# A graph-attention kernel with its head, its part ends and its node-target scores rewritten

## The edit

The table row gets 4 more columns, the target scores, which come out of the same matmul as the features; `targets`, which was a matmul over all the part's nodes and a wide pick-up on VectorE, becomes a matmul on these columns with one small pick-up for the whole part (in the head for all 25 tiles). The turn of a part is a matmul per window of 32 columns with `eye_w` on windows that VectorE has multiplied by a head mask, and ScalarE takes a group of up to 3 tiles in one instruction. In the relation and result parts the matmul gives node rows at once. `vtab` is made by 12 summed compares for a page in place of 4 blocks of 4 columns. ScalarE clears `acc` in place of GpSimd. The relation indices and the residual's bias move behind the first 8 visits. The preparation of masks moves to the start of the head.

```diff
-RW = D + 1 + 2 * H
+AD = D + 1 + 2 * H
+RW = AD + H
...
-            for k in range(3):
-                pool.wait_ge(s_rows[k], 1)
-            pool.memset(acc[:], 0.0).then_inc(s_zero, 1)
...
-                rows = bank[:, 0:m * (D + H)].rearrange("p (t c) -> p t c", t=m)
+                rows = bank[:, 0:m * (D + 3 * H)].rearrange("p (t c) -> p t c", t=m)
                 act.copy(stage[:, t:t + m, 0:D], rows[:, :, 0:D])
-                act.activation(stage[:, t:t + m, D + 1:RW].rearrange("p t (u h) -> p t u h", u=2),
-                               rows[:, :, D:D + H].unsqueeze(2).to_broadcast([P, m, 2, H]), ACT.Copy, scale=SHRINK).then_inc(s_tu, 1)
+                act.activation(stage[:, t:t + m, D + 1:RW], rows[:, :, D:D + 3 * H], ACT.Copy,
+                               scale=SHRINK).then_inc(s_tu, 1)
...
+            for k in range(3):
+                act.wait_ge(s_rows[k], 1)
+            act.activation(acc[:], ident[:, 0:1].to_broadcast([P, NW * AW]), ACT.Copy, scale=0.0).then_inc(s_zero, 1)
...
-            def pick(l, m):
-
-                for t in range(T_AT[m], T_AT[m + 1]):
-                    i = t - T_AT[m]
-                    act.wait_ge(s_turned, l * NT + t + 1)
-                    for h in range(H):
-                        rows = slice(h * C, (h + 1) * C)
-                        s = ps_part[i % 2][rows, :].rearrange("p (w h n) -> p h w n", h=H, n=S)[:, h]
-                        o = (h_fm[rows, t * P:(t + 1) * P] if l < L else diag_t[rows, i * P:(i + 1) * P])
-                        o = o.rearrange("p (w n) -> p w n", n=S)
-                        if l < L:
-                            last = act.activation(o, s, ACT.Relu if l < L - 1 else ACT.Identity, bias=bias_gat[rows, l:l + 1])
-                        else:
-                            last = act.copy(o, s)
-                    last.then_inc(s_h, 1)
...
-                pick(l, m)
+                for n, t, k in groups_of(m):
+                    act.wait_ge(s_turned, l * 2 * PARTS + n + 1)
+                    act.activation(h_fm[:, t * P:(t + k) * P], ps_part[n % 2][:, 0:k * P], ACT.Relu,
+                                   bias=bias_gat[:, l:l + 1]).then_inc(s_h, 1)
...
-                pick(L - 1, m)
+
+                act.sqrt(warm[:, 1 + 2 * m:2 + 2 * m], warm[:, 0:1])
                 root(0, m)
+                act.activation(warm[:, 2 + 2 * m:3 + 2 * m], warm[:, 0:1], ACT.Exp)
...
-            def targets(n, bank):
-                t, m = GROUPS[n % (2 * PARTS)]
-                pe.matmul(bank[:, 0:m * P], lhsT=adx_now[:],
-                          rhs=h_fm[:, t * P:(t + m) * P], start=True, stop=True).then_inc(s_ad, 1)
+            def targets(n, k, bank):
+                pe.wait_ge(s_adx, n + 1)
+                pe.matmul(bank[:, 0:k * H * H], lhsT=lane_sel[:], rhs=ad_x[:, 0:k * H * H],
+                          start=True, stop=True).then_inc(s_ad, 1)
...
-            def turn_part(l, m):
-
-                for t in range(T_AT[m], T_AT[m + 1]):
-                    i = t - T_AT[m]
-                    pe.wait_ge(s_done, l * NT + t + 1)
-                    if i >= 2:
-                        pe.wait_ge(s_h, l * NT + t - 1)
-                    for k in range(H):
-                        last = pe.transpose(ps_part[i % 2][:, k * P:(k + 1) * P], acc_w[:, t * H + k, 0:D], ident[:])
+            def table_part(l, m):
+
+                first = (l + 1) * 2 * PARTS
+                if m >= 1:
+                    targets(l * PARTS + m, PART_TILES[m - 1], ps_part[1])
+                for n, t, k in groups_of(m):
+                    pe.wait_ge(s_done, l * 2 * PARTS + n + 1)
+                    for w in range(k * H):
+                        last = pe.matmul(ps_part[n % 2][:, w * W:(w + 1) * W], lhsT=acc_w[:, t * H + w, 0:D], rhs=eye_w[:],
+                                         start=True, stop=True)
                     last.then_inc(s_turned, 1)
-                pe.wait_ge(s_h, l * NT + T_AT[m + 1])
-
-            def table_part(l, m):
-
-                first = (l + 1) * 2 * PARTS
-                pe.wait_ge(s_adu, first + 2 * m)
-                turn_part(l, m)
                 for n, _, _ in groups_of(m):
+                    pe.wait_ge(s_h, l * 2 * PARTS + n + 1)
                     table_rows(first + n, ps_part[n % 2])
-                for n, _, _ in groups_of(m):
-                    pe.wait_ge(s_tu, first + n + 1)
-                    targets(first + n, ps_part[n % 2])
+                if m == PARTS - 1:
+                    targets(l * PARTS + PARTS, PART_TILES[m], ps_part[0])
+
+            def node_rows(o, t, sel, start):
+
+                for w in range(H):
+                    last = pe.matmul(o, lhsT=sel[:, (H - 1 - w) * W:(H - 1 - w) * W + P], rhs=acc_w[:, t * H + w, 0:D],
+                                     start=start and w == 0, stop=w == H - 1)
+                return last
 
             def relation_part(m):
 
                 pe.wait_ge(s_mu, 2 * T_AT[m])
-                turn_part(L - 1, m)
                 for n, t, k in groups_of(m):
+                    pe.wait_ge(s_done, (L - 1) * 2 * PARTS + n + 1)
                     for i in range(k):
-                        last = pe.transpose(ps_part[n % 2][:, i * P:(i + 1) * P], h_fm[:, (t + i) * P:(t + i + 1) * P], ident[:])
+                        last = node_rows(ps_part[n % 2][:, i * P:(i + 1) * P], t + i, sel_all, True)
...
-                turn_part(L, m)
+                pe.wait_ge(s_done, L * 2 * PARTS + m + 1)
                 for n, t, k in groups_of(m):
                     for i in range(k):
                         o = ps_part[n % 2][:, i * P:(i + 1) * P]
-                        at = (t + i - T_AT[m]) * P
                         pe.matmul(o, lhsT=h_fm[:, (t + i) * P:(t + i + 1) * P], rhs=loop_sb[:], start=True, stop=False)
-                        last = pe.matmul(o, lhsT=diag_t[:, at:at + P], rhs=ident[:], start=False, stop=True)
+                        last = node_rows(o, t + i, sel_one, False)
...
+            def targets_spread(t, k, n_rows):
+
+                dve.wait_ge(s_tu, n_rows)
+                dve.tensor_tensor(ad_x[:, 0:k * H * H].rearrange("p (t w h) -> p t w h", w=H, h=H),
+                                  stage[:, t:t + k, AD:RW].unsqueeze(2).to_broadcast([P, k, H, H]),
+                                  mask_w[:].unsqueeze(1).unsqueeze(3).to_broadcast([P, k, H, H]),
+                                  ALU.mult).then_inc(s_adx, 1)
+
+            def targets_taken(n, t, k, bank):
+
+                dve.wait_ge(s_ad, n + 1)
+                o, ad = picked[:, 0:k * H], picked_ad[:, 0:k * H]
+                dve.tensor_tensor(o, bank[:, 0:k * H * H].rearrange("p (w h) -> p w h", h=H),
+                                  head_m[:].unsqueeze(1).to_broadcast([P, k * H, H]), ALU.mult).then_inc(s_adu, 1)
+                dve.drain()
+                dve.tensor_reduce(ad, o, AX, ALU.add)
+                dve.drain()
+                for u in range(2):
+                    dve.tensor_copy(ad_q[lanes(u), by_column(t * H, (t + k) * H, u)].rearrange("p (w q) -> p w q", q=2),
+                                    ad[lanes(u)].unsqueeze(2).to_broadcast([HALF, k * H, 2]))
...
-                for q in range(0, ROW_Q, J):
-                    num = vnum[:, q:q + J]
-                    dve.tensor_tensor(vge, num.unsqueeze(2).to_broadcast([P, J, G]),
-                                      off.unsqueeze(1).to_broadcast([P, J, G]), ALU.is_ge)
-                    dve.drain()
-                    dve.tensor_tensor(vwt, vge, step_k.unsqueeze(1).to_broadcast([P, J, G]), ALU.mult)
-                    dve.drain()
-                    dve.tensor_scalar(vclip[:], num, float(Q_NONE), top[:], ALU.max, ALU.min)
-                    dve.tensor_reduce(vsum[:], vwt, AX, ALU.add)
-                    dve.drain()
-                    dve.tensor_tensor(vtab[:, bass.ds(b * ROW_Q + q, J)], vclip[:], vsum[:], ALU.add)
+                dve.tensor_scalar(vclip[:], vnum[:], float(Q_NONE), top[:], ALU.max, ALU.min)
+                for c in range(ROW_Q):
+                    dve.scalar_tensor_tensor(passed[c], off, vnum[:, c:c + 1], step_k, ALU.is_le, ALU.mult,
+                                             accum_out=vsum[:, c:c + 1])
+                dve.drain()
+                dve.tensor_tensor(vtab[:, bass.ds(b * ROW_Q, ROW_Q)], vclip[:], vsum[:], ALU.add)
...
-            def take_targets(n, bank):
-
-                t, m = GROUPS[n % (2 * PARTS)]
-                dve.wait_ge(s_ad, n + 1)
-                o, ad = picked[:, 0:m * H], picked_ad[:, 0:m * H]
-                dve.scalar_tensor_tensor(o, bank[:, 0:m * P].rearrange("p (w n) -> p w n", n=W),
-                                         4.0 * SHRINK, eye_w[:].unsqueeze(1).to_broadcast([P, m * H, W]),
-                                         ALU.mult, ALU.mult).then_inc(s_adu, 1)
-                dve.drain()
-                dve.tensor_reduce(ad, o, AX, ALU.add)
-                dve.drain()
```

(180 more changed lines are left out.)

25 lines of the change are left out of this document (7 added, 18 removed).

## The program it belongs to

```python
for i in range(3):
    xs = (h @ Ws[i]).reshape(N, 4, 32);  xd = (h @ Wd[i]).reshape(N, 4, 32)
    e = leaky_relu(sum(xs * a_s)[src] + sum(xd * a_d)[dst], 0.2)
    alpha = softmax of e over the edges of each dst
    h = segment_sum(xs[src] * alpha, dst) + bias        # relu after layers 0 and 1
x = layernorm(x + h)
msg = (x @ W[rel])[src] + bias_term[rel]
agg = segment_sum(msg * sigmoid(sum(msg * gate_w[rel]) + gate_b[rel]), dst)
out = layernorm(x + relu(agg + x @ loop_weight))
```

## Where the time went without the edit

| | before |
|---|---|
| median of 3 runs | 4168.11 us |
| profiled execution, its own time | 4173.95 us |
| its span | 4172.1 us |
| GpSimd busy | 2998.1 us, 72% |
| TensorE matmuls busy | 2504.3 us, 60% |
| VectorE busy | 2395.6 us, 57% |
| ScalarE busy | 1560.9 us, 37% |
| chain that ended last | GpSimd 57%, issue 23%, DMA 5%, VectorE 4% |

### Its profile

One profiled execution on the slowest core, in us unless ns is written; L12 is line 12 of the kernel. 1 busy time (PEld: TensorE's weight loads), 2 busy tenths in 40 slices (PEclk: granted clock), 3 DMA queues, 4 the chain that ended last, 5 costly groups with the idle time before them and its releaser, 6 DMA issues.

```text
span 4172.1 us, 69512 instructions
## 1 busy us (share of the span) xinstructions
PE 2504.3 (60%) x13063; PEld 1937.2 (46%) x13064; DVE 2395.6 (57%) x7558; ACT 1560.9 (37%) x3247; POOL 2998.1 (72%) x3146
## 2 busy tenths in 40 slices
PE   3666666666666666666666666666665444444445
PEld 2455455455454554544545445454544333333434
DVE  6776656566675665666667577576764223332323
ACT  1555444444454544444445455455551000000000
POOL 6577777777477777777657777777744777777776
PEclk7998878787897887878789789798986555555555
DMA  4122222222122222222212232323221222222221
GB/s 102 44 56 61 57 60 56 60 56 60 37 56 56 61 56 60 56 60 56 51 45 56 56 87 56 86 56 81 56 63 47 53 52 56 53 57 52 56 52 48
DMA packets 124097, 243.22 MB, mean 58 GB/s; under 512 B 51710, under 2 KB 69739, under 8 KB 123956
## 3 DMA queue, kind: packets, MB, share of 16 engines
q0 software_dynamic: 100352, 216.56, 22.3%
q10 hardware_dynamic: 22908, 24.00, 1.9%
q1 hardware_dynamic: 696, 1.20, 0.1%
HBM read 221.59 MB, written 19.97 MB: 58 GB/s over the span
## 4 chain that ended last, share of the span: by engine, by line
POOL 57%; issue 23%; DMA 5%; DVE 4%; DVEq 4%; PE 3%; ACT 2%; SPq 1%; ACTq 0%; POOLq 0%
POOL ring L339 57%; DMA ring<-xtab,idx_gat 4%; ACT h_fm L411 1%; DVEq L920 1%; DMA ring<-gtab,idx_rel 1%; PE bank L588 1%; SPq L300 1%; DMA gtab<-gmsg 1%; DVE nmax_q L912 1%; PE bank L658 0%; DVE bank L888 0%; PE bank L576 0%; ACT gmsg L470 0%; DVE lmask L895 0%; DVE acc L905 0%
## 5 line engine op out<-in xcount | busy, mean ns | idle before, releaser
L339 POOL DMA_INDIRECT ring<-xtab,idx_gat x2352 | 2234.4, 950 | 826.4 <-issue 654.9
L339 POOL DMA_INDIRECT ring<-gtab,idx_rel x784 | 745.3, 951 | 313.8 <-issue 223.4
L588 PE MATMUL bank<-ring,pe_w 128*128 x5184 | 895.3, 326 | 68.3 <-ACT pe_w L431 23.1
L588 PEld LDWEIGHTS bank<-ring,pe_w 128*128 128x128 f32 x5184 | 767.6, 227 | 210.2 <-issue 206.8
L576 PE MATMUL bank<-ident,lmask 128*128 128x128 f32 x2592 | 483.2, 316 | 516.0 <-DVE lmask L895 512.6
L588 PE MATMUL bank<-ring,lmask 128*128 x1728 | 417.2, 419 | 539.1 <-DVE lmask L1090 539.0
L419 ACT ACTIVATE relu<-bank,ad_q 128x512 f32<-128x512 f32 x648 | 445.5, 688 | 749.1 <-PE bank L576 742.5
L582 PE MATMUL bank<-ident,pt 128*128 128x128 f32 x2592 | 485.6, 317 | 345.3 <-ACT fade L426 189.2
L431 ACT COPY pe_w<-bank 128x512 f32<-128x512 f32 x648 | 380.0, 586 | 700.8 <-PE bank L582 681.3
L588 PEld LDWEIGHTS bank<-ring,lmask 128*128 128x128 f32 x1728 | 360.9, 309 | 595.6 <-issue 593.9
L576 PEld LDWEIGHTS bank<-ident,lmask 128*128 128x128 f32 x2592 | 314.5, 156 | 671.9 <-DVE lmask L895 670.5
(11 more groups left out here) (148 smaller groups left out, 1109.0 us busy)
## 6 DMA issues: line engine op xcount, KB each, us to landing
ring<-xtab,idx_gat POOLq DMA_INDIRECT x2352
gtab<-gmsg ACTq DMA_DIRECT2D x25, 512.0 KB, 2.8
ring<-gtab,idx_rel POOLq DMA_INDIRECT x784
xtab<-stage ACTq DMA_DIRECT2D x6, 411.0 KB, 4.4
xtab<-stage ACTq DMA_DIRECT2D x6, 342.5 KB, 4.5
x_nm<-in_x_dram ACTq DMA_DIRECT2D x2, 768.0 KB, 6.0
out_dram<-x_nm ACTq DMA_DIRECT2D x2, 384.0 KB
out_dram<-x_nm ACTq DMA_DIRECT2D x2, 320.0 KB
```

The source lines that it names most:

```text
L339: pool.indirect_dma_start(ring[:, g % RING, j, 0:width], None, table, bass.IndirectOffsetOnAxis(idx[:, g, j:j + 1], 0)).then_inc(s_row[g % ...
L588: last = pe.matmul(bank[:, 0:width], lhsT=weights[:, b, j, :], rhs=ring_flat[:, bass.ds(slot * (J * RW) + j * RW, width)], start=(j == 0), ...
```

## A guess before measuring

The prediction took GpSimd's gather of 3136 indirect DMAs to bound the kernel, with time coming only from its stands: 22 + 24 + 8 + 3 = 57 us, so 4111 us, range 4088 to 4134.

## On the chip

The kernel now needs 0.8% less time.

| | before | after |
|---|---|---|
| median | 4167.75 us (4 runs) | 4135.93 us (4133.94 to 4137.48, 4 runs) |
| ratio, 95% interval | | 0.992 (0.9903 to 0.9938) |
| span of the profiled execution | 4172.1 us | 4133.6 us |
| GpSimd busy | 2998.1 us | 2979.2 us |
| TensorE matmuls busy, number | 2504.3 us, x13063 | 2531.2 us, x13352 |

The account below looks back on a forecast made before the run.

Parts of the forecast that it names:

- The gather's own cost would not follow the row's width: Gather on GpSimd: wider table rows cost nothing, as 137 and 128 columns take 950 and 951 ns.
- The way to 4198 us: Strongest counter-case: gather cost follows row bytes, 3% of 1.25 us on 2352 DMAs, 87 us, ending at 4198 us.
- The head: 22 us: Kernel start: first visit about 30 us earlier, so the gather's 22.4 us wait for a ring slot goes.
- The layer ends: 24 us: Gather's stand between layers: last part saves about 5 us, the part before about 7; two layers, 24 us.
- The relation layer: 8 us: Relation layer's last two parts: save about 8 us.
- the result part: 3 us: Result part: saves 3 us.

## Review

### Why the prediction was wrong: the new turn takes two instructions a window

The main cause of the 32 us gained is the head: GpSimd's gather, which fills the span with 3136 indirect DMAs, stood still once for 22.4 us because the ring was full and no visit had freed a slot, and this stand is gone. The reason that it was not 57 us is the new turn of a part, which costs TensorE as much as ScalarE's picks cost before. With the turn made cheap, in a kernel that leaves out the picking of heads, the gaps of the gather between layers fell by another 13.2 us. In what follows a gap is the time in which the gather stands between two layers, a window is 32 target nodes, and to turn a window is to transpose its sums on TensorE.

**The gather's own cost would not follow the row's width.** Right. With 141 columns in place of 137 an indirect DMA takes 948 ns (950 before), and 947 (951) with 128 columns in both. The way to 4198 us that the prediction named, a gather that costs 3% more, did not come.

**The head: 22 us.** Right, in size and mechanism: the prediction had the first visit 30 us earlier and the stand gone. The gather starts at 37.0 us before and after, and in layer 0 the stretch from its first to its last DMA went from 1007.3 to 984.0 us. The first scores on TensorE moved from 90.3 to 57.6 us, 33 us earlier, and only 22.4 of them could count: the ring is full at 109.5 us before and 110.6 after, whatever the visits do. Two runs bound it. With the visit table alone redone in the kernel before, the stand fell from 22.4 to 13.8 us and the time by 9.7 us. With 17 us of work put ahead of the first visit in the kernel after, a stand of 10.6 us returned and the kernel took 11 us more. So about 6 us of the head's speed-up were more than was needed. Three things made it: the ten pick-ups of target scores took 16.1 us and one takes 2.4; the visit table took 14 us and takes 4.7; and 8.5 us came from the memset of `acc`: beside it, in the kernel before, a VectorE cast of 4 columns lasted 8.70 us, and ended with it; the same cast takes 0.17 us after, with the clearing on ScalarE. In the two timelines, before first:

```profile
21.37 10.85 POOL L333 MEMSET acc<- 128x12900 f32 x1 [13.06 <-DVE pt L723]
...
23.55 8.70 DVE L758 CAST mmi<-mm 128x4 int32<-128x4 f32 x1
```

And after:

```profile
21.53 0.17 DVE L800 CAST mmi<-mm 128x4 int32<-128x4 f32 x1
```

The Trainium skill, "SBUF — State Buffer", section "Who interferes with whom", says that VectorE in its two-port mode, which a cast can take, and GpSimd contend for a pair of ports: the one that issues first has it for its whole instruction, and the other is blocked. The rows agree: the memset came first, and the cast ended 0.03 us behind it.

The head's change had a price that the prediction did not name. The residual's bias, which ScalarE's picks added before, is now one VectorE addition behind the first visits, and the indirect DMA beside it lasted 3.94 us in place of 0.94 (timeline of the kernel after):

```profile
87.30 3.49 DVE L1078 TENSOR_TENSOR x_nm<-x_nm,bias_bc 128x3200 f32<-128x3200 f32 x1
87.67 3.94 POOL L347 DMA_INDIRECT ring<-xtab,idx_gat  x1 [0.30 <-issue]
```

The DMA ends 0.82 us after the addition. The same pair stands in the traces of all three other kernels with this addition, with DMAs of 3.63 to 4.20 us, so 3 us of the gather went there. No run left the addition out.

**The layer ends: 24 us. This is the step that failed.** The prediction took 5 us for the last part, 7 us for the one before it, at each of two ends, "one ScalarE instruction for a group and the later pick-up of targets". It priced what ScalarE no longer does and gave the new turn on TensorE no price at all. Measured, the gather's gaps shrank by 4.4 and 3.7 us, 8.1 together. ScalarE's picks are indeed gone. But in the traces a transpose is one load and one matmul for a window, and an fp32 matmul with a small identity is two of each, with 128 columns of weights loaded for 32 columns moved. The last part's 12 windows take TensorE 5.33 us, where the 12 picks took ScalarE 4.5, and the 20 windows of the part before it 7.87 us, where 20 picks took 7.5. The last part's turn after:

```profile
1047.76 5.33 PE L615 MATMUL bank<-eye_w,acc 128*128 128x32 f32 x24 [2.35 <-DVE acc L982]
```

And before, the 20 picks, and the first eight windows of the last part's turn:

```profile
995.74 7.48 ACT L411 ACTIVATE h_fm<-bank,bias_gat 32x128 f32<-32x128 f32 x20 [5.38 <-PE bank L617]
...
1074.58 1.94 PE L617 MATMUL bank<-ident,acc 128*128 128x128 f32 x8 [5.73 <-DVE acc L972]
```

From the start of the division to the table's DMA the last part takes 9.6 us, 8.8 before. What was gained is the old pick-up of targets ahead of the division: 3.8 us from the last sum to the division before, 0.9 after.

Two runs show that this is on the path. With the turn as one-instruction transposes (and the picking of heads left out) the gaps fell by another 13.2 us, to 21.3 less than before, and the kernel by 15 us; with the turn's matmuls issued twice, the gaps grew by 28.4 us and the kernel by 27. So without the second instruction of the turn, and with nothing picked, the layer ends give nearly the 24 us that were forecast.

The Trainium skill, "TensorE: Matmul & The Clock Gate", section "LDWEIGHTS (loading the stationary operand)", says that what a weight load costs goes by its columns and not by the contraction dimension, and gives columns / 1.2 in ns, which is 107 ns for these 128. The trace has 24 loads of 128 columns in 5.19 us at a granted clock of 0.50, 216 ns each. That is twice the figure, and the measurement decides. Eight loads for the old transposes took 1.57 us, 196 ns each, with 128 columns moved behind each load in place of 32. So here the turn of a window lasted as long as its loads, and it now has two.

**Two more terms were not in the sum.** First, TensorE now starts to turn when a whole group of tiles is divided, and not a tile: 2.2 us after the division starts in place of 1.0 in the last part, and 3.25 in place of 1.15 in the one before it. Second, in the part before the last, ScalarE must finish its copies, issue the table's DMA and fetch the next visits' codes before it can feed TensorE again: its first copy comes 3.6 us after that DMA issue. Before, it came 4.6 us after it, and behind TensorE's matmuls for the targets, so taking these away gave 1.0 us there and then TensorE waits for ScalarE. The timeline of the kernel after:

```profile
970.60 7.87 PE L615 MATMUL bank<-eye_w,acc 128*128 128x32 f32 x40 [3.37 <-DVE acc L982]
...
978.28 2.68 PE L538 MATMUL bank<-w_gat,h_fm 128*128 128x140 f32 x10
...
981.55 0.38 ACTq L392 DMA_DIRECT2D xtab<-stage  x1
...
985.19 0.59 ACT L427 COPY pe_w<-bank 128x512 f32<-128x512 f32 x1 [3.67 <-issue]
```

And of the kernel before:

```profile
1006.43 0.37 ACTq L384 DMA_DIRECT2D xtab<-stage  x1
...
1011.07 0.59 ACT L431 COPY pe_w<-bank 128x512 f32<-128x512 f32 x1 [4.68 <-PE bank L582]
```

Over the whole kernel ScalarE's waits of this kind ahead of that copy are 51.6 us after and 19.6 us before. No run took either term away by itself; with one-instruction transposes the wait stood at 3.64 us. From the start of the division to that copy it is 17.8 us after, 17.6 before and 13.1 with one-instruction transposes.

**The relation layer: 8 us, and the result part: 3 us.** Wrong, most likely for the same reason; the prediction gave no row for either. The gap before the relation pass grew by 1.0 us, which is within what kernels with the same code there show (73.3 to 75.3 us in the four with the new code, 74.3 and 75.5 in the two with the old), so nothing was gained; the end shrank by 0.9. In the relation part `node_rows` is four matmuls a tile, eight instructions, which replace four transposes, the picks and a fifth transpose. The timeline of the last part of layer 2, after:

```profile
3106.28 5.46 PE L627 MATMUL bank<-acc,sel_all 128*128 128x128 f32 x24 [4.01 <-DVE acc L982]
...
3111.78 0.29 DVE L999 TENSOR_TENSOR x_nm<-bank,x_nm 128x128 f32<-128x128 f32 x1 [1.28 <-PE bank L627]
```

From the last sum to the end of the addition to `x_nm` it is 8.9 us after and 8.7 before. This rests on the traces; no run isolated it, so the cause is argued and not shown.

**The sum.** The head 23.2, the layer ends 8.1, the relation layer -1.0 and the result part 0.9 make 31.2 us, against 31.8 measured. That this is so close is in part luck: the head's 23.2 us hold the stand of 22.4, the 3 us lost beside the bias's addition, and probably some 2 us of the slower profiled execution of before, since the other passes show 1.9 to 3.0 us of it. The prediction's range began at 4088 and ended at 4134 us; the time is 4135.93.

### What to carry to other kernels

When work moves from one engine to another, price the new instructions on the engine that gets them, by a row of the same kind. The page of the kernel before already had fp32 matmuls as two records for each call and transposes as one: these rows are 648 visits with four matmuls (L588) and four transposes (L576) each.

```profile
L588 PE MATMUL bank<-ring,pe_w 128*128 x5184 | 895.3, 326 | 68.3 <-ACT pe_w L431 23.1
L576 PE MATMUL bank<-ident,lmask 128*128 128x128 f32 x2592 | 483.2, 316 | 516.0 <-DVE lmask L895 512.6
```

A stand behind a full buffer is worth its own length and no more, however much earlier the consumer comes. Work that is moved behind the start can land beside the engine that sets the time: here one addition held one DMA of the gather for 3 us. Before a part is shortened, look which engine comes back last to the loop behind it; it may not be the one that was shortened.

### What the runs showed of the hardware

The granted TensorE clock was at its lower level, 0.50 or 1.2 GHz, for most of the turns. TensorE had stood idle just before it fell, but for about 1 us of the turn in one of the two parts. The columns of these windows are: stretch, its length, busy time of TensorE matmul, TensorE load, VectorE, ScalarE and GpSimd, the granted TensorE clock as a share of full speed, DMA share and GB/s. The kernel after:

```profile
968.00:970.00 2.00, 0.00 (x0) 0.00 (x0) 2.00 (x9) 0.00 (x0) 1.48 (x2) 1.00 0.26 63
970.60:971.60 1.00, 1.00 (x9) 1.00 (x10) 0.75 (x5) 0.00 (x0) 0.69 (x2) 0.99 0.14 32
974.00:978.20 4.20, 4.20 (x21) 4.20 (x21) 3.04 (x10) 0.58 (x1) 3.29 (x4) 0.50 0.28 70
978.20:981.00 2.80, 2.76 (x12) 2.43 (x11) 1.24 (x4) 1.06 (x3) 2.19 (x3) 0.50 0.23 56
1043.00:1047.00 4.00, 0.95 (x7) 0.61 (x5) 2.80 (x11) 0.00 (x0) 0.00 (x0) 0.96 0.01 2
1047.00:1047.70 0.70, 0.00 (x0) 0.00 (x0) 0.70 (x4) 0.00 (x0) 0.00 (x0) 0.50 0.00 0
1047.80:1053.00 5.20, 5.20 (x25) 5.20 (x25) 1.87 (x10) 0.47 (x1) 0.00 (x0) 0.50 0.00 0
```

And the kernel with one-instruction transposes, in the table rows behind the turn:

```profile
975.50:977.00 1.50, 1.50 (x12) 1.26 (x10) 0.95 (x4) 0.95 (x3) 1.03 (x2) 1.00 0.25 54
```

In the last part the clock was 0.96 between 1043 and 1047 us, in which TensorE had 0.95 us of work in 4.00, and it was down at 0.50 in the 0.7 us before the turn began, with TensorE idle. In the part before the last, TensorE had stood idle for 3.4 us; the turn began at 0.99, and after about a microsecond the clock was 0.50. The kernel before has 0.50 in its last turns as well (1075 to 1079 us), so both turns are compared at the same level.

With one-instruction transposes the table rows of the part before the last ran at 1.00 at the first layer end: 10 records in 1.47 us in place of 2.68. So 1.2 us of the 15 gained there may be the clock and not the turn, and some 0.6 us more in the last part, whose 6 records took 1.17 us in place of 1.75. At the second layer end the table rows behind both turns took nearly what they take in the kernel after (2.54 us against 2.68, and 1.61 against 1.75), and the gap still fell from 37.79 to 32.54 us. So the clock is not what that run gained most of its time by.
